# Attention loop of a fused block: one folded-value half ahead of the output products, stage transposes behind the other half, three value buffers

**Profiler page.** How to read it: one execution, slowest core, us unless ns; L and a number is a source line. 1 busy time by engine, 2 the same in 40 slices (tenths; PEclk the granted TensorE clock), 3 DMA queues, 4 the chain that set the end, 5 groups by cost and what they waited for, 6 DMA issues and landing times. The chain is left out here.

```text
span 1022.1 us, 32080 instructions
## 1 busy us (share of the span) xinstructions
PE 910.5 (89%) x13472; PEld 719.5 (70%) x13472; DVE 737.8 (72%) x1834; ACT 479.4 (47%) x899; POOL 566.1 (55%) x516
## 2 busy tenths in 40 slices
PE   3498659999999999999998988999999999998886
PEld 3376547778777877778776866777777777777554
DVE  5766685876777676676779655878878778777655
ACT  2234323333232322223232216778787778877752
POOL 3688832343343433334354554766776766767663
PEclk9655556999999999999999997999999999999998
DMA  9212007442222222223233420000000000000001
GB/s 251 47 26 59 20 19 148 107 100 83 67 64 82 69 78 72 63 64 85 65 88 102 126 63 2 3 3 3 3 3 4 3 3 3 3 3 3 3 1 42
DMA packets 46532, 51.81 MB, mean 51 GB/s; under 512 B 22165, under 2 KB 37302, under 8 KB 46390
## 3 DMA queue, kind: packets, MB, share of 16 engines
q1 hardware_dynamic: 43472, 48.78, 18.6%
q10 hardware_dynamic: 2918, 1.01, 0.6%
HBM read 48.20 MB, written 1.57 MB: 49 GB/s over the span
## 5 line engine op out<-in xcount | busy, mean ns | idle before, releaser
L763 POOL TENSOR_TENSOR ex<-ex,xn 128x512 f32<-128x512 f32 x128 | 163.9, 1281 | 248.9 <-ACT thcb L1016 160.2
L1016 ACT ACTIVATE thcb<-ps 128x512 f32<-128x512 f32 x132 | 78.9, 598 | 205.5 <-PE ps L1874 199.5
L849 POOL TENSOR_TENSOR wu<-encC,wu 128x1024 f16<-128x1024 f32 x64 | 135.6, 2134 | 27.5 <-ACT encC L1094 27.3
L1889 PE MATMUL ps<-ex,wd 128*128 128x256 f32 x512 | 140.3, 396 | 1.3 <-POOL ex L763 0.9
L1440 DVE SCALAR_TENSOR_TENSOR ex<-thcb,ps 128x512 f32<-128x512 f32 x132 | 90.5, 686 | 50.0 <-ACT thcb L1016 45.5
L1874 PE MATMUL ps<-xnT,wg 128*128 128x256 f16 x768 | 107.1, 276 | 1.5 <-DVE ex L1446 1.4
L843 POOL TENSOR_TENSOR wd<-wd,a_sum 128x512 f32<-128x512 f32 x64 | 66.7, 1043 | 72.8 <-DVE a_sum L1571 72.6
L1874 PE MATMUL ps<-xnT,wu 128*128 128x256 f16 x768 | 106.8, 276 | 0.0
L1943 PE MATMUL ps<-wg,M 128*128 128x128 f16 x1536 | 98.5, 222 | 2.0 <-DVE wg L1540 2.0
L1943 PEld LDWEIGHTS ps<-wg,M 128*128 128x128 f16 x1536 | 93.2, 99 | 6.8 <-DVE wg L1540 2.4
L1814 PEld LDWEIGHTS ps<-eb,encC 128*128 128x128 f16 x3072 | 86.7, 98 | 14.1 <-DVE eb L1308 7.3
(11 more groups left out here) (335 smaller groups left out, 1767.5 us busy)
## 6 DMA issues: line engine op xcount, KB each, us to landing
xn<-coef_rows SPq DMA_DIRECT2D x128, 256.0 KB, 3.9
thcb<-in_L_ffn_Wg SPq DMA_DIRECT2D x8, 256.0 KB, 4.1
thcb<-in_L_ffn_Wu SPq DMA_DIRECT2D x8, 256.0 KB, 3.7
wd<-in_L_ffn_Wd SPq DMA_DIRECT2D x2, 1024.0 KB, 10.3
xtok<-in_x SPq DMA_DIRECT2D x4, 256.0 KB, 6.2
thcb<-in_ctx SPq DMA_DIRECT2D x2, 512.0 KB, 11.3
wu<-in_L_xcond_attn_wq SPq DMA_DIRECT2D x2, 512.0 KB, 11.1
wu<-in_L_xcond_attn_wk SPq DMA_DIRECT2D x2, 512.0 KB, 10.8
```

The lines of the kernel that those rows point to most:

```text
L763: nc.gpsimd.tensor_tensor(hid[:, side(m, n), :], gu[:, side(m, n), :], other, ALU.mult)\
L849: nc.gpsimd.tensor_tensor(z[:, 1, 8 * u:8 * u + 8, :], a_Zc[:, u], z[:, 0, 8 * u:8 * u + 8, :], ALU.subtract)\
L1016: nc.scalar.activation(th[:, side(m, n), :], bank(side(m, n)), ACT.Tanh, scale=0.5 / WSCALE)\
L1889: last = mm(bank(5)[:, half * HT:(half + 1) * HT], wd[:, 2 * q + p, :], hid[:, side(m, n), p * HT:(p + 1) * HT], start=(n == 0 and p == 0) ...
```

**Starting point.**

| what | value |
|---|---|
| time, median of 3 runs | 1024.77 us (1020.2 to 1024.84) |
| the profiled execution | span 1022.1 us |
| PE busy over the span | 910.5 us (89%) |
| DVE, ACT, POOL busy over the span | 737.8 (72%), 479.4 (47%), 566.1 us (55%) |
| 780 to 860 us, within the attention phase: PE busy of 80 us | 76.28 us |
| the same 80 us: weight loads, DVE, ACT, POOL | 60.43, 63.15, 62.79, 58.91 us |
| the same 80 us: granted TensorE clock | 1.00 |

**Reference program.**

```python
def mha(xq, ctx, wq, wk, wv, wo, bo):                 # H = 16 heads of DH = 64, D = 128
    q = (xq @ wq).reshape(b, sq, H, DH).transpose(0, 2, 1, 3)
    k = (ctx @ wk).reshape(b, sk, H, DH).transpose(0, 2, 1, 3)
    v = (ctx @ wv).reshape(b, sk, H, DH).transpose(0, 2, 1, 3)
    attn = jax.nn.softmax(jnp.einsum('bhqd,bhkd->bhqk', q, k) / math.sqrt(DH), axis=-1)
    out = jnp.einsum('bhqk,bhkd->bhqd', attn, v)
    return out.transpose(0, 2, 1, 3).reshape(b, sq, INNER) @ wo + bo

h1 = adaln(x, t, norm1_w, norm1_b);  x = mha(h1, h1, ...) + x        # a = 0
h2 = adaln(x, t, norm2_w, norm2_b);  x = mha(h2, context, ...) + x   # a = 1
x = glu_ff(adaln(x, t, norm3_w, norm3_b), ...) + x
```

**Modification.** On TensorE, Z(n + 1, 0) goes from behind O(n - 1) to just ahead of it, and the stage transposes (`back`, `prep_nT`, `f_nT`, `prep_x2T`) go from between Z(n + 1, 0) and Z(n + 1, 1) to behind Z(n + 1, 1). Z has three SBUF buffers instead of two, the third in `xtok`, which the attention phase doesn't use otherwise. ScalarE's wait before it writes a buffer of Z looks back three items instead of two. On VectorE, `gather`, which takes O out of PSUM, comes behind `sums(n, 1)` in every item; before, in item 1 of a stage, it came ahead of the next stage's `prep_norm`. The work of every engine is otherwise the same.

```diff
-        a_Z = wu_f[:, 0:4096].bitcast(F16).rearrange("p (r x h d) -> p r x h d", r=2, x=2, d=P)
+        a_Z = [t.bitcast(F16).rearrange("p (x h d) -> p x h d", x=2, d=P)
+               for t in (wu_f[:, 0:2048], wu_f[:, 2048:4096], xtok[:, :, :].rearrange("p t d -> p (t d)"))]
+        Z_BUFS = len(a_Z)
...
             def Z_high(n, u):
                 act.wait_ge(s["a_Z"], 2 * n + u + 1)
-                if n >= 2:
-                    act.wait_ge(s["a_O"], 2 * (n - 2) + u + 1)
-                nc.scalar.copy(a_Z[:, n % 2, 0, 8 * u:8 * u + 8, :],
+                if n >= Z_BUFS:
+                    act.wait_ge(s["a_O"], 2 * (n - Z_BUFS) + u + 1)
+                nc.scalar.copy(a_Z[n % Z_BUFS][:, 0, 8 * u:8 * u + 8, :],
...
@@ VectorE's loop
-                if n >= 1 and j == 1:
-                    gather(n - 1)
                 if ahead and j == 1:
                     prep_norm(k + 1)
                 if n == ITEMS - 3:
                     f_first_norm()
                 if 0 <= n < ITEMS:
                     sums(n, 1)
-                if n >= 1 and j != 1:
+                if n >= 1:
                     gather(n - 1)
...
@@ TensorE's loop
+                if n + 1 < ITEMS:
+                    Z(n + 1, 0)
                 if n >= 1:
                     O(n - 1, 0)
                     O(n - 1, 1)
                 if n + 1 < ITEMS:
-                    Z(n + 1, 0)
+                    Z(n + 1, 1)
                 if j == 0 and k >= 1:
                     pe.wait_ge(s["a_OT"], n)
                     back(k - 1)
...
                 if j == 3 and 0 <= k < len(STAGES) - 2 and STAGES[k + 2][1] == 0:
                     pe.wait_ge(s["a_OT"], n)
                     prep_x2T(k + 2)
-                if n + 1 < ITEMS:
-                    Z(n + 1, 1)
```

More of the change, by code:

```diff
@@ L847, in Z_low @@
                 pool.wait_ge(s["a_Z_copy"], 2 * n + u + 1)
-                z = a_Z[:, n % 2]
+                z = a_Z[n % Z_BUFS]
                 nc.gpsimd.tensor_tensor(z[:, 1, 8 * u:8 * u + 8, :], a_Zc[:, u], z[:, 0, 8 * u:8 * u + 8, :], ALU.subtract)\
@@ L2009, in O @@
                             r = slice(b * 64, (b + 1) * 64)
-                            m = mm(bank(6 + b)[:, 0:64], a_Z[r, n % 2, x, h, :],
+                            m = mm(bank(6 + b)[:, 0:64], a_Z[n % Z_BUFS][r, x, h, :],
                                    a_PT[r, v, h // 2, (h % 2) * 64:(h % 2 + 1) * 64],
```

**Forecast.** The prediction took TensorE to bound the attention phase. At most 13 to 14 us of stalls could go, less 2 us for waits elsewhere: about 12 us off 1024.8, so 1012.5 us, range 1006 to 1020.

**After the run.** Faster: a run takes 1.4% less time than it did.

The changed kernel takes 1009.32 us (median of 4 runs, 1006.44 to 1012.47); the kernel before, measured with it, 1022.55 us. The ratio is 0.9856, 95% interval 0.9816 to 0.9897: 1.4% or about 15 us faster. Span of the profiled execution: 1004.5 us, against 1022.1 us.

The account below looks back on a forecast made before the run.

Parts of the forecast that it names:

- TensorE bounds the phase, and small stalls are what is left: Attention phase, 780 to 860 us: TensorE busy 76.28 of 80 us, no other engine reaching 64; largest stall O's 11.0 us.
- Half of Z covers O's waits: On TensorE, 1.47 us of Z matmuls ahead of O cover all its 23 waits, 11.0 us, none over 0.8 us.
- The transposes' waits mostly go: Next stage's transposes, behind the second half of Z, lose most of their 3.3 us wait for normalised rows.
- waits that turn up elsewhere: 2 us taken off the gain: in item 1 VectorE has a stage's extra work, and gather now follows it.
- The third buffer lets ScalarE start before O is done: Third buffer of Z: ScalarE can start on Z before O is done; no size of its own given.
- The sum: Attention phase: 10.23 us an item against 9.8, at most 0.43 x 31 = 13 to 14 us, less 2: about 12 us.
- the floor: Attention item on TensorE: groups about 9.5 us by starts alone, plus some 0.27 for transposes, 9.8 us.
- The other side: Transposes directly ahead of S delay VectorE's maxima; 7 stages each lose 2 to 3 us net, about 1031 us; slower 0.04.

**Why the prediction was right, and where its reasons were not.**

Forecast were 1012.5 us, 12 us less, and the kernel takes 1009.32, some 15 us less by the ratio. The main cause: in the kernel before, an attention item was set by a loop through the engines: O (the matmuls of the output), then Z (those of the folded values) on TensorE, then ScalarE's four copies of Z and its two copies of the transposed probabilities, VectorE's low half of them, then the next O, 10.20 us around. With half of Z ahead of O the loop is open and a plain item falls to what TensorE's own matmuls take, 9.63 us. Over the attention phase, read from the start of the second item's scores to the start of the last O, and with the stage transposes moved behind all of Z, the time fell from 331.5 us to 317.9 us, by 13.6 us. Two intermediate kernels split the sum: the transposes moved alone gave 5.5 us, half of Z put ahead of O on top of that (with the third buffer) 9.1 us, and the move of gather (VectorE's step that takes O out of PSUM) took 1.0 us back.

Step by step:

- *TensorE bounds the phase, and small stalls are what is left.* Half right. It was busy for 95% of the stretch from 780 to 860 us, and the gain was the stalls (O's row of 11.0 us is gone). But that no other engine reaches 64 of these 80 us was taken to mean that no other engine mattered. ScalarE, busy for 79%, was in the loop that set the item: with its float32 copy of Z halved (part of the computation left out, the transposes last) the time from the first to the last matmul of O fell from 321.4 to 311.6 us, although the order on TensorE was the same.
- *Half of Z covers O's waits.* The outcome was right, the mechanism too simple. Z in front is more than a filler while O's operand gets ready: it lets ScalarE start and end its copies of Z sooner, so that the operand itself is ready earlier. In the changed kernel it is there at 747.14 us, 8.1 us behind the start of the O before (739.01), and the O that needs it starts at 748.64; in the kernel before it was there 10.1 us behind (746.18 to 756.32), just ahead of its O at 756.38. The same item of 9.62 us came with O still ahead of Z when the second transpose of the probabilities was issued one group earlier and the stage transposes last: by the same mark the phase took 313.9 us, 4.0 us less than with the change. So Z ahead of O is one of three ways shown to open the loop, not the only one.
- *The transposes' waits mostly go.* Wrong in size, right in its direction. Forecast was that most of the 3.3 us go; the waits (L1927) went to 2.5 us, because gather, which the change moved behind the sums, became what they wait for, and in item 29, where the first transposes of the feed-forward stand, the wait rose from 1.6 to 3.0 us. With gather back ahead of the norm the phase was 1.0 us shorter, and with gather between the norm and the sums (and one small computation earlier on GpSimd) 3.2 us. What the prediction took off for "waits that turn up elsewhere", 2 us, was about this. But the move of the transposes mattered far more than their own row: moved alone, they gave 5.5 us of the phase, and with Z ahead but the transposes left between O and the second half of Z, the time did not change (ratio 1.0004) and the phase fell by 2.0 us.
- *The third buffer lets ScalarE start before O is done.* True, and worth nothing. With two buffers and all else changed the phase took as long, 317.9 us; the buffer alone gave 0.2 us. With two, ScalarE starts its first copy of Z 0.97 us behind the start of O (754.60 and 753.63), with three 0.10 us (748.74 and 748.64), but there it then stands idle for 0.80 us ahead of the second half of Z, which with two it doesn't. The Trainium skill, page Perfetto Trace Analysis, section Optimization Strategy, says that a gap repeated along a stretch can mean too few buffers for the next tile. Here it did not mean that: O's repeated wait was 11.0 us with two buffers and 10.8 us with three.
- *The sum.* That the phase runs 317.1 us for 31 items or 10.23 each counts one item too many: from the start of the first of 31 O's to the start of the last, 640.41 to 956.13 us, are 30 items, 10.52 us each. With the floor of 9.8 us that leaves 0.7 us an item and not 0.43, a cap of 22 us instead of 13 to 14; less the 2 us taken off, the same sum would have said 20 us. But the floor was too low: the same 31 starts in the changed kernel lie between 638.06 and 939.04 us, 10.03 us an item, for a plain item takes 9.63 us and not 9.5, and the waits of the transposes are left. So the miscount (8 to 9 us too little) and the floor (7 us too much) nearly cancel, and that 12 us came so close to the 13.6 us of the phase is in part luck. The rest of the 15 us lies outside the phase, within the scatter of the runs.
- *The other side: transposes directly ahead of S delay the maxima.* Not seen. In the trace the residual and modulation of an item 1 end on VectorE at 764.1 us, 1.6 us behind the start of the scores S, the maxima follow at once and the matmul that needs them has no row of waits. The run with the transposes moved alone was faster, not slower.

**What to carry to other kernels.**

A wait of half a microsecond in every item of a pipelined loop need not be just a late operand. Here it was the slack of a loop of 10.20 us. Follow such a wait backwards across the engines until it comes round to itself, add up one turn, and compare it with the item. If they agree, try to shorten any of the links, also on an engine that is far from busy (ScalarE was at 79%). A transpose or copy that depends on the newest result belongs behind all work of the item that doesn't; where that isn't done, an earlier O may only move the wait to it (time ratios of 1.0004 and 0.9978 in the two kernels that had it so). After each such move look at which row the remaining waits name, since a reordering on a second engine made for symmetry (gather here) can take part of the gain back.

**What the runs showed of the hardware.**

**The clock's onset sets the scatter.** Runs of one kernel lie 5 us and more apart, and the mean clock goes with them: the changed kernel took 1006.44 and 1006.81 us at a mean granted clock of 0.924, and 1012.47 and 1011.82 us at 0.912 and 0.919. In the profiles at hand the difference is made long before the attention. From 170 to 190 us the granted clock is 1.00 in the profile of the changed kernel and 0.73 in that of the same kernel with two value buffers, whose attention starts 5 us later (first O at 643.0 instead of 638.1 us) and then takes the same time to 0.1 us. The change's row first:

```profile
170.00:190.00 20.00, 19.11 (x254) 15.54 (x251) 16.54 (x44) 7.65 (x20) 7.29 (x6) 1.00 0.55 125
```

```profile
170.00:190.00 20.00, 19.55 (x225) 15.25 (x223) 13.71 (x37) 6.52 (x16) 5.69 (x5) 0.73 0.40 90
```

Other profiles fit: with 1.00 in that stretch (third buffer alone) the first O came at 637.8 us, with 0.72 (transposes moved alone) at 642.9. Both rows above were busy for over 95% of the stretch; what decides when the level of 2.4 GHz is granted is not shown here. For changes under 1% the length of the stage in the trace was a better measure here than a median of six.

**The clock can fall behind a short idle stretch.** In the changed kernel TensorE idles for 2.96 us ahead of the last stage's transposes, and from 956 to 962 us the granted clock is 0.72, between its levels of 1.2 and 2.4 GHz: a 128x512 group of six takes 1.94 us, elsewhere 1.47. The wait of 3.05 us in item 29 had no such consequence there, while with gather between the norm and the sums a shorter one of 1.98 us at the same place was followed by 0.66. The rows from 925 to 930 us of the two, in this order:

```profile
925.00:930.00 5.00, 5.00 (x102) 4.85 (x101) 4.53 (x8) 2.53 (x5) 4.75 (x3) 1.00 0.00 0
```

```profile
925.00:930.00 5.00, 5.00 (x68) 4.81 (x64) 3.53 (x7) 1.87 (x4) 4.87 (x3) 0.66 0.00 0
```

With gather back ahead of the norm a wait of 2.09 us there was followed by 0.81, and the next group of scores took 2.26 us instead of 1.56. So the cost of a bubble isn't only its length, and it isn't the same every time; what decides it is not shown here.

**VectorE stood still beside GpSimd.** In item 29 the four 128x128 tensor_scalar instructions of the first norm (L1620) took 3.60 us when GpSimd's low half of Z ran beside them, and the longest took about as long as that whole GpSimd instruction of 2.13 us. The view of the line and the two instructions in the kernel with gather between the norm and the sums:

```profile
L1620 DVE TENSOR_SCALAR wd<-cen,sfc x4: 336/708/2087, 919.9 to 923.1; 128x128 f32<-128x128 f32 x4
```

```profile
919.75 2.13 POOL L851 TENSOR_TENSOR xtok<-encC,xtok 128x1024 f16<-128x1024 f32 x1
919.88 3.60 DVE L1620 TENSOR_SCALAR wd<-cen,sfc 128x128 f32<-128x128 f32 x4
```

In the changed kernel the same four took 1.81 us, the longest 1.04 us beside a GpSimd instruction of 1.04 us, the others 0.34 us. The Trainium skill, page SBUF — State Buffer, section Who interferes with whom, says that VectorE's second port pair is shared with GpSimd and locked for a whole instruction; the trace agrees, with 2.09 us of one instruction against 0.34 us undisturbed. So the norm, which could start 1.94 us earlier (919.88 instead of 921.82 us), took 1.79 us longer and ended only 0.15 us earlier; most of the gain expected of it went there.
